# One sparse-expert layer: expert tiles in two passes that carry each token's running sum, in place of a combination stage

## The chip, the cores and the metric

The kernel runs on one core of one Trainium2 chip. The metric is the device time of one execution in microseconds (us), the median of several runs.

## The reference

A language-model block: token embedding and a causal convolution give h, attention with quantised linear layers is added, and then a mixture-of-experts layer. Only the last part is touched by the change (4096 tokens of 512 features, 8 experts of hidden size 256, a shared network of hidden size 512, two experts per token):

```python
xf = layernorm(h).reshape(-1, D)
logits = xf @ gate_w
top_logits, top_idx = jax.lax.top_k(logits, 2)
top_gates = jax.nn.softmax(top_logits, axis=-1)
gates = jnp.sum(jax.nn.one_hot(top_idx, E) * top_gates[..., None], axis=1)
hid = gelu(jnp.einsum('nd,edh->neh', xf, w1) + b1)
out_e = jnp.einsum('neh,ehd->ned', hid, w2) + b2
routed = jnp.einsum('ne,ned->nd', gates, out_e)
shared = gelu(xf @ shared_w1 + shared_b1) @ shared_w2 + shared_b2
return h + (routed + shared).reshape(B, S, D)
```

## The kernel before

The embedding and attention phase comes first, up to about 907 us. It leaves two tables in HBM: `h1_rows` (h in f32) and `x2_rows` (the normed row as two f16 terms, high and low, 2048 bytes a token). `ffn_phase` follows. Each engine has its own program there; they meet by semaphores (`until` waits for the count that belongs to a turn or tile, `link` chains VectorE's ops one behind the other). Every product is made of three f16 matmuls, high by high, high by low and low by high.

1. **Opening.** GpSimd takes a maximum over the partitions for the weight scales and does four small set-up ops (`set_up`), ScalarE and VectorE split the shared weights, SyncE loads constants and biases (L1334 to L1345).
2. **Shared turns** (`in_turns`: turn 0, a loop of six, turn 7). A turn b has 512 tokens in four tiles. TensorE: the up product in four parts (L1786), the logits (L1795), the transposes of the next turn's x (`columns`, L1767), four down products (L1815). ScalarE applies gelu and makes the high half, VectorE the low half (L1588). The down result, with h and the shared bias (added to `h1t` by GpSimd, L1400), goes to `base`, and SyncE stores it to `base_rows`. Beside this the turn scales and splits expert b's weights: VectorE takes maxima of the staged weights (L1523), `expert_scales` makes powers of two (L1567 to L1580), ScalarE the high halves (L1471) and VectorE the low halves (L1619). The second down product waits for the maxima (`e_max`), as their transpose stands before it.
3. **Routing**, once for all tokens: VectorE picks the two experts of each token (L1636 to L1643), TensorE counts them by a triangular matrix, VectorE scans, gives each choice a slot in expert order and builds one-hot matrices of the slot's lane and tile (L1681 to L1687), and TensorE multiplies these to the list of token numbers per slot.
4. **Expert tiles** (`in_steps`): both choices together fill 72 tiles of 128 slots. GpSimd copies the tile's token numbers to `now` (L1406) and gathers the rows of x, four tiles ahead (L1408). TensorE transposes (L1842), makes the up product (L1856) and the down product (L1868) of different tiles in one step. VectorE copies the tile's expert weights in two halves (`load_w`, L1711), makes the low half of the gelu result (L1717), and `rows` (L1725) writes result and bias; SyncE stores the rows to `expert_rows`.
5. **Combination**: for each of 32 token tiles GpSimd gathers the two expert rows of every token (L1430), SyncE loads `base` rows (L1375), VectorE adds both with their gates (L1748, L1751), SyncE stores the output (L1378).

## Time and profile before

| | |
|---|---|
| median of 3 runs | 1538.77 us (1537.55 to 1542.4) |
| span of the profiled execution | 1544.1 us |
| its time beside the span | not listed apart; the span lies 5.3 us above the median |
| mean granted TensorE clock | 0.864 |
| TensorE busy | 1111.7 us (72%) |
| VectorE busy | 906.6 us (59%) |
| ScalarE busy | 717.5 us (46%) |
| GpSimd busy | 424.0 us (27%) |
| moved by DMA | 194.52 MB |

In the rows, PE is TensorE's matmuls, PEld its weight loads, DVE VectorE, ACT ScalarE, POOL GpSimd and SPq the queue of SyncE. L with a number is a line of the kernel before. "out<-in" names tiles or tensors; "idle" or square brackets tell how long the engine stood idle before the op and what ended that. q0 is the queue of DMAs that GpSimd issues (all indirect ones), q1 that of SyncE.

### The profile page before, as it was taken

The page shows a single profiled execution, that of the slowest core. Times are in us where ns is not written, and L with a number is a line of the kernel's source. Part 1 is how long each engine was busy: PE and PEld are TensorE (multiplying, and loading weights), DVE is VectorE, ACT ScalarE, POOL GpSimd, SP SyncE. Part 2 cuts the span into 40 slices and gives each one's busy share as a digit, 9 for nine tenths or more (in the row PEclk, how much of TensorE's full clock was granted, in tenths as well). Part 3 has the DMA queues.
Part 4 walks back from the last instruction along what each step waited for, and adds up shares of the span by engine and source line. Part 5 has one row for each costly group of instructions (what it writes and reads, how often), then busy time and mean ns, then how long its engine had stood idle before and what let it go on. Part 6 is the DMA issues. An engine that isn't in the chain of part 4 may idle for free. (4 is left out here: it accounts for less than half of the span.)

```text
span 1544.1 us, 29810 instructions
## 1 busy us (share of the span) xinstructions
PE 1111.7 (72%) x9660; PEld 621.4 (40%) x9660; DVE 906.6 (59%) x1704; ACT 717.5 (46%) x1097; POOL 424.0 (27%) x603
## 2 busy tenths in 40 slices
PE   2266888888888888878778519899943999996000
PEld 1123344344453444434343204444423777774000
DVE  5544555765667566665553334555567788886434
ACT  1224457474665746657354314333321777774000
POOL 4062202212222131222202011212112444443664
PEclk9557989999899999999898659999976999999555
DMA  4061320524405244241521244444421555555888
GB/s 143 27 162 44 94 78 25 173 75 123 123 20 158 69 123 123 59 149 40 151 70 51 94 141 157 144 152 174 136 82 35 163 170 170 170 170 175 270 285 269
DMA packets 98115, 194.52 MB, mean 126 GB/s; under 512 B 12305, under 2 KB 35089, under 8 KB 94865
## 3 DMA queue, kind: packets, MB, share of 16 engines
q1 hardware_dynamic: 85840, 155.07, 31.6%
q0 software_dynamic: 12224, 38.81, 8.8%
q8 instruction: 29, 0.48, 0.1%
q14 instruction: 22, 0.17, 0.0%
HBM read 115.58 MB, written 77.59 MB: 125 GB/s over the span
## 5 line engine op out<-in xcount | busy, mean ns | idle before, releaser
L828 DVE TENSOR_REDUCE mx<-ps_s 128x2 f32<-128x256 f32 (+3 forms) x256 | 209.6, 819 | 139.5 <-PE ps_s L996 137.0
L630 ACT ACTIVATE pT<-ps_s,escale 128x1024 f32<-128x1024 f32 (+3 forms) x256 | 203.3, 794 | 177.6 <-PE ps_s L1024 176.8
L994 PE MATMUL ps_s<-big 96*128 96x384 f16 (+3 forms) x512 | 136.3, 318 | 61.0 <-DVE mx L828 39.0
L1022 PE MATMUL ps_s<-big 101*128 101x256 f16 (+3 forms) x512 | 138.6, 322 | 43.9 <-DMA big<-mT 22.4
L465 POOL TENSOR_TENSOR parts<-qk,parts 128x512 f16<-128x512 f32 x64 | 74.0, 1157 | 230.8 <-ACT parts L590 230.8
L1711 DVE COPY big<-f_ew 128x1024 int32 (+1 forms) x144 | 100.6, 699 | 37.1 <-PE f_ps L1856 13.1
L1856 PE MATMUL f_ps<-f_xgT,big 128*128 128x128 f16 x1728 | 109.0, 220 | 1.9 <-ACT f_xgT L1482 1.9
L1024 PE MATMUL ps_s<-maskb,identb 128*128 128x128 bf16 x512 | 107.7, 229 | 0.0
L996 PE MATMUL ps_s<-maskb,identb 128*128 128x128 bf16 x512 | 107.5, 229 | 0.0
L1868 PE MATMUL f_ps<-big,f_gp 128*128 128x512 f16 x432 | 105.0, 379 | 1.6 <-DVE f_gp L1717 1.6
L1408 POOL DMA_INDIRECT f_x2t<-x_rows,f_now x76 | 89.3, 1176 | 59.9 <-POOL f_now L1406 58.2
L994 PEld LDWEIGHTS ps_s<-big 96*128 96x128 f16 x512 | 51.7, 102 | 131.3 <-DVE mx L828 70.3
L1040 PE MATMUL ps_o<-pT,V 128*32 128x512 f32 (+3 forms) x1024 | 103.6, 479 | 0.6 <-ACT pT L630 0.6
L1856 PEld LDWEIGHTS f_ps<-f_xgT,big 128*128 128x128 f16 x1728 | 100.1, 98 | 2.6 <-issue 2.1
L1044 PE MATMUL ps_den<-pT,head_of 128*32 128x512 f32 (+3 forms) x1024 | 100.7, 468 | 0.0
L811 DVE TENSOR_TENSOR qk<-ps_f,abc 128x512 f32<-128x512 f32 x64 | 44.2, 690 | 95.7 <-PE ps_f L966 95.6
L1482 ACT COPY f_xgT<-f_ps 128x1024 f16<-128x1024 f16 x72 | 72.7, 1011 | 48.5 <-PE f_ps L1842 42.1
L1022 PEld LDWEIGHTS ps_s<-big 101*128 101x128 f16 x512 | 51.7, 102 | 92.1 <-ACT pT L630 37.2
L1815 PE MATMUL f_ps<-f_sw2p,f_gp 128*128 128x512 f16 x384 | 86.9, 379 | 1.7 <-DVE f_gp L1588 1.7
L1786 PE MATMUL f_ps<-f_xT,f_sw1p 128*128 128x512 f16 x384 | 84.2, 379 | 4.3 <-DVE f_ew L1580 3.3
L1400 POOL TENSOR_TENSOR f_h1t<-f_h1t,f_sb2r 128x512 f32<-128x512 f32 x32 | 42.3, 1353 | 163.2 <-DMA f_h1t<-h_rows 163.2
L966 PE MATMUL ps_f<-fxqT,wq 128*128 128x512 bf16 x256 | 72.8, 411 | 8.4 <-DVE qk L811 7.7
(250 smaller groups left out, 2083.3 us busy)
## 6 DMA issues: line engine op xcount, KB each, us to landing
big<-qk_rows SPq DMA_DIRECT2D x96, 256.0 KB, 5.3
expert_rows<-big SPq DMA_DIRECT2D x72, 256.0 KB, 2.0
qk_rows<-parts SPq DMA_DIRECT2D x64, 256.0 KB, 5.7
h_rows<-h SPq DMA_DIRECT2D x8, 1024.0 KB, 4.4
wstage<-h_rows SPq DMA_DIRECT2D x8, 1024.0 KB, 8.0
h_rows<-wstage SPq DMA_DIRECT2D x32, 256.0 KB, 4.3
x_rows<-x2p SPq DMA_DIRECT2D x32, 256.0 KB, 2.1
f_x2t<-x_rows SPq DMA_DIRECT2D x8, 1024.0 KB, 7.5
```

The source lines that it names most:

```text
L630: nc.scalar.activation(pT[:, k % 2, 2 * q:2 * q + 2, 0:w], ps_s2[:, :, 0:w], ACT.Exp, scale=escale[:, 0:1]).then_inc(p_ready[0], 1)
L828: nc.vector.tensor_reduce(mx[:, g % 2, i, 2 * q:2 * q + 2], ps_s1[:, :, 0:(i + 1) * P], axis=AX, op=ALU.max).then_inc(s1_read[0], 1)
L994: nc.tensor.matmul(ps_s1[:, e, 0:(i + 1) * P], QS[0:KPARTS, g, j, i * P:(i + 1) * P], KS[0:KPARTS, g, j, 0:(i + 1) * P], start=True, stop= ...
L996: last = nc.tensor.matmul(ps_s1[:, e, i * P:(i + 1) * P], identb[:, :], maskb[:, 0, :], start=False, stop=True)
L1022: nc.tensor.matmul(ps_s2[:, e, 0:w], KS[0:KPARTS + MROWS, g, j, s * P:(s + 1) * P], QS[0:KPARTS + MROWS, g, j, s * P:N], start=True, stop= ...
L1024: last = nc.tensor.matmul(ps_s2[:, e, 0:P], identb[:, :], maskb[:, 1, :], start=False, stop=True)
L1040: nc.tensor.matmul(ps_o[DH * j:DH * j + DH, s * P:N], V[:, s, (HG * g + j) * DH:(HG * g + j + 1) * DH], pT[:, k % 2, j, 0:w], start=(s == ...
L1044: last = nc.tensor.matmul(ps_den[DH * j:DH * j + DH, s * P:N], head_of[:, g, :], pT[:, k % 2, j, 0:w], start=(k == 0), stop=(k == G * NT - 1))
L1408: nc.gpsimd.indirect_dma_start(out=xg[:, z, :], out_offset=None, in_=x2_dram, in_offset=bass.IndirectOffsetOnAxis(ap=now[:, z:z + 1], axis ...
L1711: nc.vector.tensor_copy(wcur[:, z % 2, a:c], ew[:, bass.ds(expert, 1), a:c].rearrange("p o w -> p (o w)")).then_inc((c_w1, c_w2)[which][0], 1)
L1856: last = nc.tensor.matmul(PS[:, 2 + z % 2, f * P:(f + 1) * P], w1v[:, k, wa, f * P:(f + 1) * P], xgT[:, z % 2, k, xa, :], start=(m == 0), ...
L1868: last = nc.tensor.matmul(PS[:, 4 + z % 2, :], gq[:, z, f, ga_, :], w2v[:, f, wa, :], start=(m == 0), stop=(m == 3 * FE - 1))
```

## The change

- **Rows.** The tables `x2_rows`, `base_rows` and `expert_rows` go. One table `token_rows` has a row of 4224 bytes per token: half 0 is the normed row, half 1 two gates and the base row. One spare row of zeros stands for the empty slots.
- **Two passes.** First choices fill 39 tiles, second choices another 39, 78 together. A gather brings the whole row of each slot's token; ScalarE (`gates`) multiplies the slot's gate with the expert's scale, `rows` adds gate times the down result to the sum in the row, and GpSimd scatters: in pass one half 1 back to the table, in pass two the sum to the output. Empty slots of a scatter are out of bounds and dropped. A ring of 8 tiles holds the rows, gathers run 6 tiles ahead, GpSimd's part is straight code without loops.
- **Between the passes.** Tiles 39 to 43 are gathered ahead in their half 0 alone; their sums are gathered (`gather_sums`) when all scatters of pass one have landed, and `c_base` tells ScalarE. Gather 44 follows behind that.
- **Combination.** It goes, with its loads, gathers and stores.
- **Choice, gates and biases in the shared turn.** The logits of a turn come first. VectorE chooses the experts and makes the gates in between its low halves, GpSimd raises e to the difference of the logits and keeps running one-hot sums (`seen`). Expert biases and the shared bias are one more matmul of each down product, with the gates in bf16 pieces as the other operand; for this TensorE transposes `gs` and ScalarE copies the result.
- **Opening.** TensorE and VectorE wait for 16 set-up steps of GpSimd instead of four; SyncE waits for them too before the spare row and the biases.
- **Routing.** What is left: tile starts from the counts, slots, one-hots of 39 instead of 72 tiles, and token numbers in three forms (to gather, to scatter, halves).

The core of the diff:

```diff
+HALF = C + 16
...
-    x2_dram = nc.dram_tensor("x2_rows", [B * N, 2 * C], F16, kind="Internal").ap()
+    rows_dram = nc.dram_tensor("token_rows", [B * N + 1, 2 * HALF], F32, kind="Internal").ap()
...
-    TILES = 2 * TT + E_
+    HALF_TILES = TT + E_ - 1
+    TILES = 2 * HALF_TILES
...
-    D = 4
+    RING = 8
+    FULL, REST = TILES // RING, TILES % RING
+    AHEAD = 6
...
+    halves_dram = rows_dram.rearrange("n (a c) -> (n a) c", a=2)
...
+        ring = sb("f_ring", [P, RING, 2 * HALF], F32)
+        ring_all = ring[:, :, :].rearrange("p z c -> p (z c)")
+        x2t = ring_all[:, 0:NT * C].rearrange("p (i c) -> p i c", i=NT)
+        h1t = ring_all[:, NT * C:2 * NT * C].rearrange("p (i c) -> p i c", i=NT)
+        xT = ring_all[:, 2 * NT * C:3 * NT * C].bitcast(F16).rearrange("p (k a n) -> p k a n", k=KT, a=2)
+        base = ring_all[:, 3 * NT * C:3 * NT * C + NT * (HALF + 16)].rearrange("p (i c) -> p i c", i=NT)
+        B_SECOND, B_FIRST, B_ROW = 16, 17, 18
...
+            sp.wait_ge(set_up, 8 + E_)
+            for a in range(2):
+                sp.dma_start(halves_dram[2 * B * N + a:2 * B * N + a + 1, :],
+                             tsel[0:1, :, :, :].rearrange("p k m e -> p (k m e)")[:, 0:HALF]).then_inc(spare_row, 16)
+            for dst, src in ((ew[:, :, WB1:WB1 + FE].bitcast(F32), b1), (stage_b2, b2_rows), (terms[:, :], terms_in)):
...
+                sp.dma_start(rows_dram[bass.ds(b * N, N), HALF - 16:2 * HALF].rearrange("(i p) c -> p i c", p=P),
+                             base).then_inc(base_stored[0], 16)
...
-            with sp.Fori(0, TILES // D) as t:
-                for z in range(D):
-                    until(sp, c_y, D * t, z + 1)
-                    sp.dma_start(y_dram[bass.ds((D * t + z) * P, P), :], yt[:, z, :]).then_inc(c_store[z][0], 16)
-            until(sp, base_stored, B, 0)
-            with sp.Fori(0, TT // D) as t:
-                for z in range(D):
-                    until(sp, d_store[z], t, 0)
-                    sp.dma_start(bt[:, z, :], base_dram[bass.ds((D * t + z) * P, P), :]).then_inc(d_base[z][0], 16)
-                for z in range(D):
-                    until(sp, d_done[z], t, 1)
-                    sp.dma_start(out[bass.ds((D * t + z) * P, P), :], bt[:, z, :]).then_inc(d_store[z][0], 16)
...
+                until(pool, dlt_ready, b, 1)
+                nc.gpsimd.tensor_tensor(exd[:, :], ebase[:, :], dlt[:, :], ALU.pow).then_inc(exd_ready[0], 1)
+                until(pool, oh_ready, b, 1)
                 for i in range(NT):
-                    nc.gpsimd.tensor_tensor(h1t[:, i, :], h1t[:, i, :], sb2r[:, :], ALU.add).then_inc(h1b_done[0], 1)
+                    if i or not first:
+                        until(pool, seen_step, b, i)
+                    nc.gpsimd.tensor_tensor(seen[:, bass.ds(b * NT + i + 1, 1), :, :], seen[:, bass.ds(b * NT + i, 1), :, :],
+                                            oh[:, bass.ds(b * NT + i, 1), :, :], ALU.add).then_inc(seen_step[0], 1)
...
+            def gather(n):
+                t, z = n // RING, n % RING
+                if t:
+                    pool.wait_ge(c_store[z][0], 16 * t)
+                if split(n):
+                    nc.gpsimd.indirect_dma_start(
+                        out=ring[:, z, 0:HALF], out_offset=None, in_=halves_dram,
+                        in_offset=bass.IndirectOffsetOnAxis(ap=half_i[:, 0, n - HALF_TILES:n - HALF_TILES + 1], axis=0)
+                    ).then_inc(c_gather[z][0], 16)
...
+            def scatter(n):
+                z = n % RING
+                pool.wait_ge(c_y[0], n + 2)
+                if n < HALF_TILES:
+                    nc.gpsimd.indirect_dma_start(
+                        out=halves_dram, out_offset=bass.IndirectOffsetOnAxis(ap=to_i[:, n:n + 1], axis=0),
+                        in_=ring[:, z, HALF - 1:2 * HALF - 1], in_offset=None,
+                        bounds_check=2 * B * N - 1, oob_is_err=False).then_inc(c_store[z][0], 16)
...
+            pool.wait_ge(tokens_ready, 1)
+            pool.wait_ge(base_stored[0], 16 * B + 1)
+            for n in range(AHEAD):
+                gather(n)
+            for n in range(TILES):
+                scatter(n)
+                if n == HALF_TILES - 1:
+                    for z in range(RING):
+                        pool.wait_ge(c_store[z][0], 16 * ((HALF_TILES - z + RING - 1) // RING))
+                    for m in range(n + 1, n + AHEAD):
+                        gather_sums(m)
+                    for m in range(AHEAD - 1):
+                        pool.wait_ge(c_sums[m], 16)
+                        pool.sem_inc(c_base[0], 1)
+                if n + AHEAD < TILES:
+                    gather(n + AHEAD)
...
+            def gates(t, z):
+                expert = act.value_load(texp_i[0:1, bass.ds(RING * t + z, 1)], min_val=0, max_val=E_ - 1)
+                until(act, c_base, RING * t, z + 1)
+                until(act, c_gather[z], t, 16)
+                nc.scalar.activation(gw[:, z:z + 1], ring[:, z, HALF + 1:HALF + 2], ACT.Copy,
+                                     scale=ew[:, bass.ds(expert, 1), WYDN].bitcast(F32)).then_inc(c_gate[0], 1)
...
+            def biases():
+                first, second = gp[:, FS - 1, 0, :].bitcast(BF16), gp[:, FS - 1, 1, :].bitcast(BF16)
+                link(nc.vector.tensor_scalar(stage_b2, stage_b2, wup[:, 1:2], None, ALU.mult))
+                link(nc.vector.tensor_copy(first, stage_b2))
...
+            def choose(b, k, step):
+                src = (L, L2)[k]
+                one = oh[:, bass.ds(b * NT, NT), k, :]
+                step(nc.vector.tensor_reduce(v12[:, k, :], src[:, :, :], axis=AX, op=ALU.max))
+                step(nc.vector.tensor_tensor(same[:, :, :], src[:, :, :], per_expert(v12[:, k, :]), ALU.is_equal))
+                step(nc.vector.tensor_tensor(same[:, :, :], same[:, :, :], prior[:, :].unsqueeze(1).to_broadcast([P, NT, E_]),
+                                             ALU.mult))
+                step(nc.vector.tensor_reduce(m12[:, k, :], same[:, :, :], axis=AX, op=ALU.max))
+                step(nc.vector.tensor_tensor(one, same[:, :, :], per_expert(m12[:, k, :]), ALU.is_equal))
+                if k == 0:
+                    step(nc.vector.scalar_tensor_tensor(L2[:, :, :], one, MASKED, L[:, :, :], ALU.mult, ALU.add))
...
+                choose(b, 0, step)
+                lows(0)
+                choose(b, 1, step)
+                nc.vector.tensor_tensor(dlt[:, :], v12[:, 1, :], v12[:, 0, :], ALU.subtract).then_inc(dlt_ready[0], 1)
+                dve.sem_inc(oh_ready[0], 1)
+                lows(1)
+                gates(b, step, first)
+                lows(2)
+                gate_pieces(b, step)
+                lows(3)
...
-            with dve.Fori(0, TT // D) as t:
-                for z in range(D):
-                    until(dve, d_gather[z], t, 32)
-                    until(dve, d_base[z], t, 16)
-                    nc.vector.scalar_tensor_tensor(bt[:, z, :], yg[:, z, 0, :], gate[:, 0, bass.ds(D * t + z, 1)],
-                                                   bt[:, z, :], ALU.mult, ALU.add).then_inc(d_acc[0], 1)
-                    until(dve, d_acc, D * t, z + 1)
-                    nc.vector.scalar_tensor_tensor(bt[:, z, :], yg[:, z, 1, :], gate[:, 1, bass.ds(D * t + z, 1)],
-                                                   bt[:, z, :], ALU.mult, ALU.add).then_inc(d_done[z][0], 1)
...
+                until(pe, gs_ready, b, 1)
+                for half in range(2):
+                    last = nc.tensor.transpose(PS[:, 4, 384:512].bitcast(BF16)[:, half * P:(half + 1) * P],
+                                               gs[:, 2 * half:2 * half + 2, :].rearrange("p i c -> p (i c)"), identb[:, :])
+                last.then_inc(gT_done[0], 1)
...
+                    until(pe, gT_ready, b, 1)
+                    p0 = P // 2 * (i % 2)
+                    nc.tensor.matmul(PS[:, 6 + i % 2, :], gT[p0:p0 + PAIRED, i // 2, :], b2s[p0:p0 + PAIRED, :], start=False,
+                                     stop=True).then_inc(down_done[0], 1)
...
+                until(dve, c_down, RING * t, z + 1)
+                until(dve, c_gate, RING * t, z + 1)
+                nc.vector.scalar_tensor_tensor(ring[:, z, HALF + 1:HALF + 1 + C], PS[:, 4 + z % 2, :], gw[:, z:z + 1],
+                                               ring[:, z, HALF + 2:HALF + 2 + C], ALU.mult, ALU.add).then_inc(c_y[0], 1)
```

## Rows read from the trace of the kernel before

**Rows 1.** The page's slices of the span, in tenths busy.

```profile
PE   2266888888888888878778519899943999996000
```

**Rows 2.** Windows: per stretch busy us (operations) by engine, TensorE clock, DMA share, GB/s.

```profile
core 0: us, PE busy (x) PEld busy (x) DVE busy (x) ACT busy (x) POOL busy (x), PEclk, DMA share, GB/s
1215.00:1400.00 185.00, 185.00 (x2284) 142.21 (x2281) 152.23 (x241) 139.49 (x241) 82.89 (x120) 1.00 0.53 170
...
1427.00:1544.00 117.00, 0.00 (x0) 0.00 (x0) 47.23 (x64) 0.00 (x0) 68.74 (x91) 0.50 0.84 273
```

**Rows 3.** Chain of waits, shared turns: start us, us, what.

```profile
928.58 10.54 PE f_ps L1786 x48
...
954.63 10.53 PE f_ps L1786 x48
...
1114.36 10.53 PE f_ps L1786 x48
```

**Rows 4.** Chain of waits, expert tiles 60 apart.

```profile
1223.25 1.34 PE f_ps L1856 x24
...
1408.25 1.34 PE f_ps L1856 x24
```

**Rows 5.** Chain of waits, the last expert row.

```profile
1418.08 0.76 DVE big L1725
```

**Rows 6.** Timeline of the opening.

```profile
908.71 0.67 SPq L1345 DMA_DIRECT2D f_ew<-in_b  x1
...
923.72 0.14 POOL L1389 IOTA f_part<- 128x1 f32 x1 [11.15 <-issue]
```

**Rows 7.** Timeline from the last expert weights through the routing.

```profile
1140.76 2.48 DVE L1619 SCALAR_TENSOR_TENSOR f_ew<-big,f_eup,f_ew 128x1024 f16<-128x1024 f32 x2 [1.49 <-ACT f_ew L1471]
...
1148.49 0.19 DVE L1643 TENSOR_TENSOR f_dlt<-f_v 128x32 f32<-128x32 f32 x1
...
1159.38 4.42 DVE L1681 TENSOR_TENSOR big<-f_lanesb,f_lohi 128x4096 bf16<-128x4096 bf16 x1
1163.73 2.55 DVE L1684 TENSOR_TENSOR big<-f_lanesb,f_lohi 128x2304 bf16<-128x2304 bf16 x1
```

**Rows 8.** Combination gathers, issue to landing.

```profile
DMA to landing us min/median/max: 3.4/5.1/7.1
```

**Rows 9.** Groups by form, 1215 to 1400 us, VectorE's weight copy.

```profile
L1711 DVE COPY big<-f_ew 128x1024 int32 x60 | 41.7, 695 | 16.4 <-issue 9.7 <-PE f_ps L1856 6.6
```

**Rows 10.** Line L1408, the gathers of the expert tiles.

```profile
L1408 POOL DMA_INDIRECT f_x2t<-x_rows,f_now x76: 967/1166/1340, 1185.6 to 1409.5; - x76
```

**Rows 11.** Timeline of GpSimd in the combination.

```profile
1423.86 0.95 POOL L1430 DMA_INDIRECT f_ew<-expert_rows,f_now  x1 [0.30 <-issue]
```

**Rows 12.** DMA queues, 1215 to 1400 us: packets, MB, share of 16 engines.

```profile
q0 software_dynamic: 4763, 15.63, 30.2%
q1 hardware_dynamic: 8640, 15.73, 22.6%
```

**Rows 13.** Timeline of the third shared turn and the scales before it.

```profile
979.27 0.15 DVE L1567 COPY f_eall<-f_ps 128x3 f32<-128x3 f32 x1
...
981.68 0.16 DVE L1580 TENSOR_TENSOR f_ew<-f_ehdn,f_edown 128x1 f32 x1
...
981.89 10.53 PE L1786 MATMUL f_ps<-f_xT,f_sw1p 128*128 128x512 f16 x48 [0.74 <-DVE f_ew L1580]
...
984.38 2.48 DVE L1619 SCALAR_TENSOR_TENSOR f_ew<-big,f_eup,f_ew 128x1024 f32 x2 [1.84 <-ACT f_ew L1471]
...
999.76 2.75 PE L1815 MATMUL f_ps<-f_sw2p,f_gp 128*128 128x512 f16 x12
```

**Rows 14.** Groups by form of GpSimd, whole span.

```profile
L459 POOL TENSOR_TENSOR frstd<-fvare,neghalf 128x4 f32<-128x4 f32 x8 | 9.1, 1141 | 80.3 <-DVE fvare L750 80.3
...
L434 POOL MEMSET mm<- 128x512 f16 x1 | 0.5, 516 | 0.0
```

**Rows 15.** DMA issues: KB, median us to landing.

```profile
f_ew<-in_b SPq DMA_DIRECT2D x1, 8.0 KB, 5.7
```

More of the change, by code:

```diff
@@ L1437, in _ @@
+            for z in range(RING):
+                pool.wait_ge(c_store[z][0], 16 * ((TILES - z + RING - 1) // RING))
+                pool.wait_ge(c_gather[z][0], 16 * ((TILES - z + RING - 1) // RING))
         @block.scalar
@@ new lines, in gates @@
+            def gates(b, step, first):
+                until(dve, exd_ready, b, 1)
+                step(nc.vector.tensor_scalar(gden[:, :], exd[:, :], 1.0, None, ALU.add))
+                step(nc.vector.reciprocal(gate[:, 0, :], gden[:, :]))
+                step(nc.vector.tensor_tensor(gate[:, 1, :], exd[:, :], gate[:, 0, :], ALU.mult))
+                if not first:
+                    until(dve, base_stored, b, 0)
+                nc.vector.tensor_copy(base[:, :, B_FIRST], gate[:, 0, :])
+                nc.vector.tensor_copy(base[:, :, B_SECOND], gate[:, 1, :])
@@ L1582, in turn, with step, lows @@
             def turn(b, first, last):
                 row = ew[:, bass.ds(b, 1), :].rearrange("p o w -> p (o w)")
-                if first:
-                    columns(0)
-                for f in range(FS):
+                n = [0]
+                def step(ins):
+                    n[0] += 1
+                    ins.then_inc(g_step[0], 1)
+                    until(dve, g_step, b, n[0])
+                def lows(f):
                     until(dve, ghi_done, b, f + 1)
@@ L1775, in turn @@
                 until(pe, xT_odd, b, 2)
+                for i in range(NT):
+                    m = 0
+                    for k in range(KT):
+                        for xa, wa in PAIRS:
+                            last = nc.tensor.matmul(PS[:, 0, i * E_:(i + 1) * E_], xT[:, k, xa, i * P:(i + 1) * P],
+                                                    gwp[:, k, wa, :], start=(m == 0), stop=(m == 3 * KT - 1))
+                            m += 1
+                last.then_inc(lg_done[0], 1)
                 if not first:
@@ L1789, in turn @@
                     last.then_inc(up_done[0], 1)
+                if not last_turn:
+                    until(pe, lg_read, b, 1)
+                    columns(b + 1)
                 until(pe, gelu_done, b, 3)
-                for i in range(NT):
-                    m = 0
-                    for k in range(KT):
-                        for xa, wa in PAIRS:
-                            last = nc.tensor.matmul(PS[:, 4, P + i * E_:P + (i + 1) * E_], xT[:, k, xa, i * P:(i + 1) * P],
-                                                    gwp[:, k, wa, :], start=(m == 0), stop=(m == 3 * KT - 1))
-                            m += 1
-                last.then_inc(lg_done[0], 1)
-                if not last_turn:
-                    columns(b + 1)
+                until(pe, gs_ready, b, 1)
[3 more added lines that the diff above has]
+                last.then_inc(gT_done[0], 1)
                 until(pe, glo_done, b, FS)
+                if first:
+                    pe.wait_ge(b2_ready, 1)
                 for i in range(NT):
@@ L1826, in _ @@
             for m in range(2 * TT):
                 if m % TT == 0:
[L1828 to L1832 removed]
+                    pe.wait_ge(hot, 1 + m // TT)
+                at = m // TT * 2 * HALF_TILES
@@ L1871, in down, with step @@
                 last.then_inc(c_down[0], 1)
-            def step(t, k, first, last):
-                if not last or k + 2 < D:
+            def step(t, k, end):
+                if k + 2 < end:
                     turn(*tile(t, k + 2))
-                if k >= -1 and (not last or k + 1 < D):
-                    up(*tile(t, k + 1), k < 1)
+                if k >= -1 and k + 1 < end:
+                    up(*tile(t, k + 1), isinstance(t, int) and t == 0 and k < 1)
                 if k >= 1:
```

488 lines of the change are left out of this document (248 added, 240 removed).

## The prediction

> **What bounds the kernel now.** I read the page's slices first: TensorE is at 8 to 9 tenths through the shared turns and the expert tiles, drops between them, and is at 0 in the last three slices [rows 1]. So the end is no stage of matmuls, and what it costs is read from the windows: from 1427 us on TensorE does nothing, VectorE is busy 47 of 117 us, and the DMA engines carry 273 GB/s at a share of 0.84 [rows 2]. That is the combination. The chain of waits then gives the cadences. Up products of the shared turns begin at 928.58, at 954.63 and then every (1114.36 - 954.63)/6 = 26.62 us [rows 3]. An expert tile takes (1408.25 - 1223.25)/60 = 3.083 us [rows 4]; TensorE is busy all of it, VectorE 82%, ScalarE 75% [rows 2]. The last expert row starts at 1418.08 and ends at 1418.84 [rows 5]. The opening, in which TensorE waits for GpSimd's set-up (from 923.7), and the routing behind the last weights (from 1140.76 + 2.48 = 1143.24) leave TensorE idle too [rows 6, 7].
>
> The profile's span is 1544.1 us and the median of the runs 1538.8, 5.3 less. I work out a difference on the span and take it off the median.
>
> **A. Combination removed.** It is the time from 1418.8 to 1544.1, 125.3 us [rows 5]. In its place stands one scatter behind the last row. No scatter is in this trace; the nearest are the indirect gathers of the combination, 3.4 to 7.1 us from issue to landing, median 5.1 [rows 8]. With little ahead of it I take 4.0, and 0.3 each before and behind: 4.6. **-120.7** (bounds -121.3 to -117.6).
>
> **B. Expert tiles.** 39 tiles in each pass, 78 for 72: 6 x 3.083 = **+18.5**, if TensorE still sets the pace. Per tile:
> - TensorE has the same 8 transposes, 24 and 6 matmuls.
> - VectorE has the same two weight copies, low part and row; one register load less, one wait for the gate more.
> - ScalarE gains one 128x1 activation with its expert load, about 0.2 us (a 128x32 op of VectorE is 0.19 [rows 7]) of the 0.76 it has free [rows 2].
> - GpSimd loses a copy and its loop registers and gains a second indirect DMA. A gather takes 0.97 to 1.34 us, middle 1.17, beside the weight copies [rows 10]; behind the tiles it is 0.95 with 0.30 before it [rows 11]. Two are 2 x (1.17 + 0.3) = 2.94 of 3.083. Hidden, barely.
> - The DMA engines: q0 took 30.2% of 185 us for 60 gathers, 0.93 us each; a row of 4224 bytes for 2048 makes 1.92. SyncE's 60 stores took 22.6%, 0.70 each [rows 12]; a scatter of which 18% of the lanes fall out of bounds is 0.59 by them, and 0.96 by the gathers with nothing dropped. Sum 2.5 to 2.9 of 3.083. Hidden, barely.
>
> I keep 3.083, as gathers are issued six tiles ahead. On GpSimd the question is VectorE's copies, 0.70 us twice a tile [rows 9]: a gather beside them is stretched by 0.37 at most, not by their whole length. The Trainium skill, "SBUF — State Buffer", its box on DVE blocking DMA, says that GpSimd cannot write descriptors while VectorE runs such a copy, and gives about 3.1 us against 0.62 alone. The trace here has 1.17 against 0.95, so a small part of that. With the page's 3.1 for each of two, a tile would be 6.2 us and my sum 243 us higher.
>
> **C. The seam between the passes.** Behind row 38 its scatter starts (0.3) and lands (5); GpSimd issues five gathers of sums at 1.25 each (6.2), waits for the last (3.1 more), gives the leave, and only then issues gather 44, which lands 5 later: 19.6 us. TensorE, two steps on at 3.08 less the 0.9 of the row, would have wanted tile 44 at 5.3. The loss is 14.3, and with the clock to come back **+15**. Bounds: 9, with landings of 3.4 and tile 44 hardly late, to 20 with 7.1 [rows 8].
>
> **D. Shared turns.** VectorE gains 27 small ops per turn (choice, gates, pieces); GpSimd changes four hidden adds for a power (1.14 us [rows 14]) and four small sums. The loop's scale chain does 14 ops in 2.6 us [rows 13], 0.19 each; a linked 128x32 op is 0.23 [rows 7], and with loop registers 0.3: 6.2 to 8 us in all. Where do they lie? A turn now begins with the logits, ahead of the up product. VectorE is in the low halves of the last expert's weights until 5.1 (984.38 + 2.48 is 5.0 behind the up product at 981.89 [rows 13]). Then scale and first choice to 7.4, low part 0 to 8.1, second choice to 9.9, low part 1, the power, gates to 12.4, low part 2, pieces to 15.4, low part 3 to 16.1, where ScalarE and TensorE alone would allow 14.3. Then x columns 1.3, weight maxima 2.5: 19.9. TensorE's second down product waits for these, as it does now at 999.76 [rows 13]. Three down products, each with a bias matmul, 3 x (2.75 + 0.3): the turn ends at 29.1. With 0.23 per op it ends at 27.4. I take 28.5: 6 x (28.5 - 26.62) = +11.3. First turn, straight code, 27.5 for 26.05: +1.5. Last turn to the end of its weights 32.1 for 1143.24 - 1114.36 = 28.9: +3.2. Bounds for the eight: +6 to +28.
>
> **E. Opening.** TensorE now waits for 16 set-up steps. The memset of 2176 columns is 2.2 us (0.52 per 512 [rows 14]), the small ones some 1.5: GpSimd is through 3.7 us later, at 927.9. Only then does SyncE issue two spare rows, b1, biases and terms, 0.65 each (b1 went out at 908.71 before, hidden [rows 6]), and VectorE waits for all of it before its first columns. They are issued by 930.9 and land up to 5.7 later [rows 15]. I take 933.5; columns to 934.8, logits at 934.9 where the up product stood at 928.6: **+6.3** (bounds 4 to 10). The 8 bias ops (4 us) lie beside the first up products. Turns and opening: +16.0 + 6.3 = **+22.3**.
>
> **F. Routing.** From the end of the weights, 1143.24, to the first one-hot, 1159.38, are 16.1 us [rows 7]. Left of that are 10 tiny ops (1.6), three of 512 columns (2.2) and five of 64 (1.2): 5.0, so -11.1. The place one-hots shrink from 72 to 39 columns; two ops of 2.55 [rows 7] and a shorter one save about 2.5 per half: -5.0. The token numbers take 12 ops for 3: +2.1. The first gather is twice as long, +0.7, with no copy ahead, -0.5. **-13.8** (bounds -17 to -11).
>
> **Sum.** -120.7 + 18.5 + 15 + 22.3 - 13.8 = -78.7: a span of 1465.4, a time of 1538.8 - 78.7 = **1460 us**.
>
> **Rivals.**
> 1. *The transfers set the tile's pace.* For: 2.5 to 2.9 us of engine time a tile, and the combination, with two queues, was at 0.84 on the mean [rows 2]. 2.9/0.84 = 3.4, 78 x 0.35 = +27: 1487. GpSimd with its longest gather, 2 x (1.34 + 0.3) = 3.28, gives +15: 1475. Against: both need their worst row all the time. Chance 0.20.
> 2. *GpSimd is locked out during every weight copy.* 2 x (0.95 + 0.3) + 2 x 0.7 = 3.9 us a tile, 78 x 0.82 = +64: 1524. Against: 1.17 and not 1.65 in the rows. Chance 0.06. This is the mechanism of the page named above; the trace disagrees with its size.
> 3. *Slower than before: an indirect DMA costs GpSimd more with longer rows or with a bounds check.* No row shows a scatter, or a row over 2 KB. It decides from 78.7/78 = 1.01 us more a tile, when the two together need 4.1. Twice 0.97 for each makes 2 x (1.94 + 0.3) = 4.48, +1.40 x 78 = +109: 1569. Against: 0.95 us is 7 ns for a row of the list; that leaves little that length could double. Chance 0.06.
> 4. *Cheaper turns and seam.* Turns of 27.2 us and landings of 3.4: -10 and -6: 1444. It needs VectorE's small ops to fit into its waits. Chance 0.13.
>
> **How the numbers follow.** The forecast, 1447 to 1474, has 0.55. The range takes in rivals 4 and 1 and the bounds of C, D and E: 1436 to 1502. Outside are rivals 2 and 3 and thin ends, below 0.2. Less than 0.3% (4.6 us) can't be told from no change here. Faster: 0.55 + 0.20 + 0.13 + 0.06 = 0.94, less 0.02 for a tile pace past rival 2: 0.92. Slower 0.07, same 0.01.
>
> **What the profile after would show.** A: no end stretch with TensorE at 0. B: up products 3.08 us apart away from the seam, a DMA share of 0.8 to 0.9, indirect DMAs near 1.2. If tiles are 3.3 or more apart: a gather that landed late beside full DMA engines is rival 1, a GpSimd always busy rival 2 or 3. C: one hole of 14 us midway, ended by gather 44. D: loop turns 28.5 apart, the second down product waiting for the maxima. E: the first up product near 936. F: 32 us from the last weights to the first expert transpose. It would be wrong above all through the tile's pace: 0.1 us there is 7.8 us.

## The result, and the profile after

The changed kernel takes 1493.7 us (median of four runs, 1488.1 to 1499.7), the kernel before beside it 1540.6: ratio 0.970, interval 0.967 to 0.973. It is faster and inside the range, but by 47 us, not by the 79 of the forecast. The profiled execution took 1488.09 us, with a span of 1486.2.

The slices of the span, as in [rows 1], with the granted clock and the DMA share:

```profile
PE   2266878888788888888787633999996489977896
...
PEclk9566999999999999999989756999998599999999
DMA  4052132532415335053430224335433267646663
```

The empty end of [rows 1] is gone; there is a dip in the middle of the tiles, and pass two is not at 9 all along. I cut both spans at the same events. The first load of the FFN stands at 894.8 us, at 906.9 before. What lies ahead of it is attention, which the diff doesn't touch, and in the twelve profiled executions of this kernel and its variants below it took 894.8 to 906.9: the 12 us are no part of the change and are left out.

| stage, us | before | after | change | predicted |
|---|---|---|---|---|
| E: first load of the FFN to the first product of turn 0 | 21.7 | 23.2 | +1.5 | +6.3 |
| D: eight turns, to the last expert weights | 214.7 | 227.2 | +12.5 | +16.0 |
| F: routing, to the first expert transposes | 46.7 | 31.6 | -15.1 | -13.8 |
| B + C: 78 tiles and the seam, to the end of the last row | 228.9 | 299.3 | +70.4 | +33.5 |
| A: from there to the end of the span | 125.3 | 10.2 | -115.1 | -120.7 |
| sum | 637.2 | 591.4 | -45.8 | -78.7 |

Of the 33 us that are missing, the tiles took 36.9 and the end 5.6; opening, turns and routing gave 9.6 back. The tiles in windows, with the columns of [rows 2], before and after the seam:

```profile
1215.00:1300.00 85.00, 77.82 (x909) 54.65 (x907) 60.68 (x97) 60.30 (x120) 49.46 (x48) 1.00 0.69 218
1350.00:1380.00 30.00, 26.48 (x308) 18.64 (x306) 21.06 (x35) 21.35 (x43) 17.99 (x18) 1.00 0.67 213
```

TensorE was busy all of such a window before; now it is idle for 7 of 85 us. And nothing else is full: VectorE 71%, ScalarE 71%, GpSimd 58%, the DMA engines 0.69. An idle first engine with no full second one points to a round of latencies that sets the pace. The chain of waits shows the round (start us, us, what):

```profile
1230.80 4.35 DMA f_ring<-token_rows,f_from_i
...
1235.20 0.62 PE f_ps L1966 x8
1235.82 1.34 PE f_ps L1981 x24
1237.16 1.31 PE f_ps L1993 x6
...
1238.49 0.76 DVE f_ring L1845
...
1240.08 1.02 POOL token_rows L1456
...
1241.40 4.54 DMA f_ring<-token_rows,f_from_i
```

From one gather to the next on the chain are 1241.40 - 1230.80 = 10.6 us: a landing, the transposes, the up and down products, the row, 0.8 until GpSimd has seen it, the scatter, 0.3, and the next gather. These are not neighbouring tiles. In one step TensorE transposes tile k+2, does the up products of k+1 and the down product of k-1. The gather of n+6 is issued behind the scatter of n, and its transposes stand in front of the down product of n+3. So a round takes the kernel from row n to row n+3 only: 10.6 / 3 = 3.53 us per tile, and rows 5 to 37 of pass one came 3.53 apart on the mean. What the trace says of the line with the whole gathers, over both passes:

```profile
L1439 POOL DMA_INDIRECT f_ring<-token_rows,f_from_i x73: 937/971/1712, 1171.6 to 1461.3; - x73
...
  PEld f_ps L1966: 63.0, 64
  PE f_ps L1966: 40.8, 50
...
DMA to landing us min/median/max: 4.2/4.4/6.5
```

In most tiles TensorE waited for a gather (its matmuls 50 times in 73, its weight loads 64 times), while GpSimd needed 0.97 us for one, where [rows 11] have 0.95. The seam, on GpSimd (timeline, with idle time and releaser), and the hole that it leaves on TensorE:

```profile
1324.78 1.01 POOL L1456 DMA_INDIRECT token_rows<-f_ring,f_to_i  x1 [1.12 <-DVE f_ring L1845]
1327.79 0.97 POOL L1446 DMA_INDIRECT f_ring<-token_rows,f_half_i  x1 [1.99 <-DMA token_rows<-f_ring,f_to_i]
...
1332.82 1.25 POOL L1446 DMA_INDIRECT f_ring<-token_rows,f_half_i  x1 [0.30 <-DMA f_ring<-token_rows,f_half_i]
1338.18 1.40 POOL L1439 DMA_INDIRECT f_ring<-token_rows,f_from_i  x1 [4.10 <-DVE f_ring L1845]
```

```profile
1332.71 2.74 PE L1981 MATMUL f_ps<-f_xgT,big 128*128 128x128 f16 x24 [5.58 <-ACT f_xgT L1533]
...
1343.12 1.03 PE L1966 MATMUL f_ps<-f_ident,f_ring 128*128 128x128 f16 x8 [6.13 <-DMA f_ring<-token_rows,f_from_i]
1343.95 2.52 PE L1981 MATMUL f_ps<-f_xgT,big 128*128 128x128 f16 x24
```

There are two holes and not the one of the forecast. The first, 5.6 us up to 1332.7, is the wait for the first running sums: ScalarE makes no gate for row 39 until they have landed, and its copy for TensorE's next products stands behind that gate. The second, from 1337 to 1343, is ended by gather 44, as forecast. Rows 38 to 41 came 8.59, 5.26 and 10.77 us apart, 15.4 over three tiles at 3.08. The end of the chain of waits, against [rows 5]:

```profile
1475.18 0.93 POOL out_h L1461
1476.11 0.73 issue
1476.84 0.98 POOL out_h L1461
```

The last row ends at 1476.0, the last scatter is issued at 1476.8 and lands 2.1 us later; then 7.3 us pass without an instruction or a packet until 1486.2. The opening (chain of waits), against [rows 6]:

```profile
901.30 6.98 issue
908.28 0.14 POOL f_part L1399
...
909.54 1.85 POOL f_ring L1407
911.39 0.46 POOL f_prior L1409 x8
...
913.89 2.55 DMA f_terms<-in_terms_in
...
917.96 1.05 PE f_ps L1888 x36
```

The set-up takes 3.6 us (908.28 to 911.85) where it took 0.5, so it adds 3.1 for the 3.7 of the forecast. But it begins 4.1 us sooner after the all-reduce of the maxima (the timeline has 7.05 us of idle time, not the 11.15 of [rows 6]), and the last constants land 4.6 us behind the set-up.

### The profile page after: what moved, and what is told of

It reads as the page before. It is cut to its first block and busy times, and to the rows that moved or that the text cites. A ratio compares the mean times of both kernels' runs of the same rounds, so it can differ in the third digit from the quotient of the medians.

```text
span 1486.2 us, 29613 instructions
## 1 busy us (share of the span) xinstructions
PE 1142.4 (77%) x9889; PEld 630.0 (42%) x9937; DVE 900.0 (61%) x1851; ACT 746.8 (50%) x1204; POOL 399.8 (27%) x536
## 3 DMA queue, kind: packets, MB, share of 16 engines
q0 software_dynamic: 18576, 61.33, 13.1%
## 5 line engine op out<-in xcount | busy, mean ns | idle before, releaser
L1023 PE MATMUL ps_s<-big 101*128 101x256 f16 (+3 forms) x512 | 134.8, 315 | 43.6 <-DMA big<-mT 22.1
L1832 DVE COPY big<-f_ew 128x1024 int32 (+1 forms) x156 | 109.5, 702 | 39.3 <-issue 24.9
L1981 PE MATMUL f_ps<-f_xgT,big 128*128 128x128 f16 x1872 | 121.6, 223 | 6.1 <-ACT f_xgT L1533 6.1
L1993 PE MATMUL f_ps<-big,f_gp 128*128 128x512 f16 x468 | 114.9, 382 | 0.9 <-DVE f_gp L1838 0.9
L1981 PEld LDWEIGHTS f_ps<-f_xgT,big 128*128 128x128 f16 x1872 | 112.0, 100 | 6.7 <-issue 6.4
L1533 ACT COPY f_xgT<-f_ps 128x1024 f16<-128x1024 f16 x78 | 78.1, 1001 | 52.0 <-PE f_ps L1966 51.1
L1845 DVE SCALAR_TENSOR_TENSOR f_ring<-f_ps,f_gw,f_ring 128x512 f32<-128x512 f32 x78 | 58.6, 751 | 66.5 <-PE f_ps L1993 60.6
L1439 POOL DMA_INDIRECT f_ring<-token_rows,f_from_i x73 | 73.7, 1009 | 73.1 <-DVE f_to_i L1822 47.3
L1902 PE MATMUL f_ps<-f_ring,f_sw1p 128*128 128x512 f16 x384 | 85.8, 384 | 0.0
L1966 PE MATMUL f_ps<-f_ident,f_ring 128*128 128x128 f16 x624 | 49.5, 223 | 41.7 <-DMA f_ring<-token_rows,f_from_i 40.8
```

Of the source, the lines that this page charges most:

```text
L1023: nc.tensor.matmul(ps_s2[:, e, 0:w], KS[0:KPARTS + MROWS, g, j, s * P:(s + 1) * P], QS[0:KPARTS + MROWS, g, j, s * P:N], start=True, stop= ...
L1832: nc.vector.tensor_copy(wcur[:, z % 2, a:c], ew[:, bass.ds(expert, 1), a:c].rearrange("p o w -> p (o w)")).then_inc((c_w1, c_w2)[which][0], 1)
L1902: last = nc.tensor.matmul(PS[:, 4 + f % 2, :], sw1p[:, k, wa, f * P:(f + 1) * P], xT[:, k, xa, :], start=(m == 0), stop=(m == 3 * KT - 1))
L1981: last = nc.tensor.matmul(PS[:, 2 + z % 2, f * P:(f + 1) * P], w1v[:, k, wa, f * P:(f + 1) * P], xgT[:, z % 2, k, xa, :], start=(m == 0), ...
L1993: last = nc.tensor.matmul(PS[:, 4 + z % 2, :], gq[:, z % 4, f, ga_, :], w2v[:, f, wa, :], start=(m == 0), stop=(m == 3 * FE - 1))
```

## Experiments

A row here is VectorE's operation of a tile's row, by its start, in the one profiled execution of each kernel; the ratio is of the medians of all runs. "Steady" is the mean distance of rows 5 to 37 and of rows 45 to 73; "seam" is rows 37 to 45 less eight tiles at 3.08.

| kernel | steady, us | seam | rows 0 to 77 | ratio to before |
|---|---|---|---|---|
| changed kernel (6 ahead, 8 buffers) | 3.53 / 3.71 | 17.2 | 287.2 | 0.970 (0.967 to 0.973) |
| 5 ahead | 6.10 / 6.39 | 35.6 | 479.1 | 1.094 (1.091 to 1.097) |
| 7 ahead | 3.24 / 3.22 | 13.2 | 257.4 | 0.955 (0.951 to 0.958) |
| 7 ahead, longer rows | 3.68 / 3.56 | 14.4 | 283.6 | 0.971 (0.968 to 0.973) |
| 7 ahead, early half gather | 3.26 / 3.33 | 11.3 | 258.6 | 0.949 (0.944 to 0.953) |
| the same, waits for sums one by one | 3.26 / 3.16 | 8.9 | 251.0 | 0.946 (0.940 to 0.951) |
| 7 ahead, 12 buffers | 3.10 / 3.14 | 13.1 | 249.8 | 0.944 (0.939 to 0.949) |
| 9 ahead, 12 buffers, both at the seam | 3.085 / 3.09 | 8.2 | 242.8 | 0.938 (0.934 to 0.943) |

**Seven tiles ahead.**

```diff
-    AHEAD = 6
+    AHEAD = 7
```

> The changed kernel with the gathers issued seven tiles ahead of the tile that is scattered, in place of six. Theory 1 (a loop of latencies: row n, scatter n, gather n+6, its landing, transposes of tile n+6, which stand in TensorE's order in front of row n+3, so that three tiles take the 10.6 us of one round, 3.55 each): the round then has four tiles to cover it, 10.6 / 4 = 2.65 us, which is under the 3.083 us of work that TensorE had per tile before; so 3.08 to 3.15 us per tile, up products that no longer wait for a gather, and about 33 us less than the changed kernel: ratio to the kernel before 0.945 to 0.955, some 1461 us. Theory 2 (the DMA engines, or the one queue of indirect transfers, or GpSimd's instructions set 3.55 us): the pace stays at 3.5 to 3.6 us and the time at 1490 to 1497 us.

1467.2 us. The steady pace fell from 3.53 to 3.24, with the same bytes and instructions; the DMA share rose to 0.77. Theory 2 is out. But 3.08 was not reached. A chain of waits of this kernel shows a longer round:

```profile
1247.34 0.76 DVE f_ring L1845
...
1248.38 1.54 POOL f_ring L1439
...
1250.23 0.72 POOL token_rows L1456
...
1251.72 4.97 DMA f_ring<-token_rows,f_from_i
```

The next row on this chain starts at 1260.0: 12.7 us over four tiles, 3.17 each, where I had counted 10.6. Two terms are longer. The gather lands 4.97 us after its issue; the median rose from 4.4 to 4.9. And the scatter of the row starts 2.1 us behind it in place of 0.8, as a gather that was late itself stands ahead of it on GpSimd. That one took 1.54 us, beside two weight copies of VectorE. The median of the gathers rose from 0.97 to 1.21 by their place: by the timelines some 60 of 72 now ran beside a copy (median 1.25), the others took 0.97; in the changed kernel a dozen of 73 did. So a round counted at the slow pace was too short for the fast one. What made the gathers late, twelve buffers show below.

**Five tiles ahead.**

```diff
-    AHEAD = 6
+    AHEAD = 5
```

> The changed kernel with the gathers issued five tiles ahead. Theory 1: one round of 10.6 us then covers two tiles, 5.3 us per tile, 1.75 us more on each of some 70 tiles that run in the steady stage: about +120 us, some 1615 us, and a DMA share in the tile stage that falls from 0.69 to about 0.46. Theory 2: bytes and instructions are the same, so 3.5 to 3.6 us per tile and 1490 to 1500 us.

1683.1 us: worse than theory 1 said, and in its direction. Rows came in pairs, 3.08 and some 9 us apart, so the round over two tiles is 12.2 us on the mean and not 10.6. The chain says why:

```profile
1302.40 4.01 DMA f_ring<-token_rows,f_from_i
...
1306.46 1.03 PE f_ps L1966 x8
1307.49 2.26 PE f_ps L1981 x24
1309.75 1.31 PE f_ps L1993 x6
```

Transposes and up products took 1.03 and 2.26 us where they were 0.62 and 1.34. From 1200 to 1400 us the granted clock was 0.82 of full on the mean, where it was 1.00 with six ahead: TensorE ran parts of each round at 1.2 GHz behind its idle time. The wait made the matmuls on its own chain slower: +1.75 us a tile was expected, +2.57 measured.

**Longer rows.** Seven ahead; the main line of the diff beside that:

```diff
-HALF = C + 16
+HALF = C + 144
```

> Seven tiles ahead, and every half of a row 128 columns longer, so that a gather moves 5248 B of a row in place of 4224 and a scatter of pass one 2624 in place of 2112; the added columns are not used. The arithmetic is the same. The DMA engines were busy 0.69 of 3.55 us, 2.45 us per tile; 24% more is 3.04 us. Theory 1: the engines are then just about as long per tile as TensorE (3.08), so that the pace is 3.1 to 3.4 us and the time 0 to 20 us over the kernel with seven ahead. Theory 2 with the DMA engines as the bound: 3.55 x 1.24 = 4.4 us per tile, about +65 us on the changed kernel. If the pace stays at 3.08, the margin of the transfers is larger than the share of busy time says.

1492.1 us, 25 more than with seven ahead. Steady 3.68 us: above theory 1's range, below theory 2's 4.4. 24% more bytes cost 0.44 us a tile though the DMA share only came to 0.82:

```profile
1215.00:1300.00 85.00, 74.20 (x887) 53.66 (x885) 59.36 (x93) 59.70 (x116) 52.33 (x47) 1.00 0.82 263
```

Gathers now landed in 6.1 us and scatters in 5.1 (4.3 and 3.0 in this window of the changed kernel), and the gathers, which need the buffer of a tile just stored, stood 43.5 us in all behind scatters' landings. So with eight buffers the added bytes came back as latency; a DMA share of 0.82 is no bound by itself, as the next run shows. As an estimate, these rows at 3.08 us a tile would need a share of 0.82 x 3.68 / 3.08 = 0.98. So rival 1's resource is close for longer rows, though it isn't what set 3.53. No run has longer rows with twelve buffers.

**Twelve buffers.** The part of the diff beside six joined semaphores:

```diff
-    RING = 8
+    RING = 12
```

> Seven tiles ahead with twelve buffers for rows in place of eight; six semaphores are joined with others to make room. With eight buffers, a gather seven tiles ahead waits for the store of the tile before the one just scattered, whose landing took 3 to 5 us; the mean pace there is 3.215 us, not 3.083. Theory 1 (that wait is what is left over 3.083): 3.08 to 3.12 us per tile, 7 us less than the kernel with seven ahead and eight buffers. Rival (the transfers themselves land late by turns, at a DMA share of 0.77): the pace stays at 3.17 to 3.25 us and the time within 3 us.

3.10 us in pass one and 3.14 in pass two; 1459.4 us. In the window TensorE had no idle time, at a DMA share of 0.82:

```profile
1215.00:1300.00 85.00, 85.00 (x1048) 65.10 (x1046) 70.09 (x111) 69.45 (x139) 56.49 (x55) 1.00 0.82 252
```

The rival is out: the wait for a buffer was what was left. Gathers landed later than with eight buffers (5.3 against 4.9 in this window) without harm, and GpSimd's median for one was 0.97 again, at a higher DMA share.

**Early half gather at the seam.** The call is moved ahead of the wait for the stores:

```diff
                 if n == HALF_TILES - 1:
+                    gather(n + AHEAD)
...
-                if n + AHEAD < TILES:
+                if n + AHEAD < TILES and n != HALF_TILES - 1:
```

> Seven tiles ahead, and at the seam one thing moved: the half gather of tile 45 (its activations) is issued right after the last scatter of pass one, while its landing is awaited, in place of a whole gather after all running sums have landed; its running sum follows as a seventh gather of sums. With seven ahead the seam has rows 38 to 42 at 8.5, 6.3, 3.3 and 7.5 us, and the 7.5 is TensorE waiting for gather 45, issued 16 us after row 38. Theory 1 (the late gather causes that stall): 7.5 becomes 3.1 to 3.6, 4 us less in all, so that the seam costs about 9 us in place of 13. Rival (the seam's time is the landing of the stores and sums, and any gather ahead of them only delays them): row 39 comes 1 to 1.3 us later, and the sum of the four steps stays within 1 us of 25.6.

Rows 39 to 43 came 6.26, 3.12, 3.08 and 5.36 us apart, for 6.27, 3.30, 7.48 and 3.08: the stall of 7.48 went, and 2.3 us of it came back one tile later, where TensorE waited for gather 46. GpSimd had issued that one at 1338.23 only, behind 3.87 us of waiting for the last sums. The seam fell from 13.2 to 11.3, half the expectation. Rows 0 to 77 took no less, since the steady pace of pass two was 3.33 here.

**Waits for sums one by one.** `admit` waits for one tile's sums and tells ScalarE. Against the kernel before it:

```diff
+                if n > HALF_TILES and n + 1 < TILES:
+                    admit(n + 1)
                 scatter(n)
...
-                    for m in range(AHEAD):
-                        pool.wait_ge(c_sums[m], 16)
-                        pool.sem_inc(c_base[0], 1)
+                    admit(HALF_TILES)
+                    admit(HALF_TILES + 1)
```

> As the kernel before it, and GpSimd no longer waits for all seven running sums before it goes on: it waits for two, and for each further one ahead of the scatter that comes one tile earlier. With seven ahead its next gather stood 4.17 us behind that wait. Theory 1: the scatter of tile 39 and the gathers of 46 and 47 are issued 4 us earlier; as the gathers then have that much more lead, a stall of TensorE there goes: 0 to 3 us less than the kernel with the early half gather, and no more than 10 us over the steady pace for the whole seam. Rival: the gathers were in time anyway and the difference is within 1 us.

The seam is 8.9 us, and the scatter follows the last gather of sums with no wait (timeline of GpSimd):

```profile
1325.00 0.95 POOL L1447 DMA_INDIRECT f_ring<-token_rows,f_half_i  x1 [0.30 <-issue]
1326.25 1.01 POOL L1468 DMA_INDIRECT out_h<-f_ring,f_to_i  x1 [0.30 <-issue]
```

Rows 0 to 77 took 7.6 us less than in the run before, but only 2.4 of it is the seam; most of the rest is the pace of pass two, 3.16 for 3.33, which the edit doesn't touch (3.22 with seven ahead alone).

What is left of the seam is the last row's scatter, its landing and the landing of the first sums (8.52 us between rows 38 and 39), and TensorE's slower clock behind it.

**Nine ahead, twelve buffers, both at the seam.** The edits above together, with `AHEAD = 9`.

> Twelve buffers, nine tiles ahead, and both changes at the seam. Theory 1 (what is left is jitter of landings, which more lead takes up): 3.08 to 3.10 us per tile, 8 to 10 us less in the 76 tile steps than with seven ahead and eight buffers, and 4 to 7 us less at the seam: about 1450 to 1455 us where the kernel with seven ahead takes 1467. Rival (GpSimd, whose two instructions and gaps are 2.6 to 2.9 us of each 3.08, or the DMA engines, hold the pace however far ahead the gathers are): 3.2 us per tile and only the seam's 4 to 7 us.

1447.3 us, ratio 0.938: better than both kernels, by 6.2% and 3.2%. Theory 1 holds; the pace is 3.085 and TensorE is busy all of the window, in pass two as well:

```profile
1215.00:1300.00 85.00, 85.00 (x1044) 65.05 (x1042) 70.15 (x111) 69.23 (x138) 57.24 (x55) 1.00 0.77 244
1345.00:1420.00 75.00, 75.00 (x926) 57.62 (x924) 61.42 (x98) 60.80 (x122) 58.85 (x49) 1.00 0.82 258
```

From the first expert transposes to the end of the last row are 254.8 us, +26.0 on before, where B + C said +33.5.

**First choice twice.**

```diff
                 choose(b, 0, step)
+                choose(b, 0, step)
                 lows(0)
```

> The changed kernel with the first choice of each shared turn (six chained VectorE instructions, about 1.7 us in a turn) done twice; the second time writes the same values. Theory 1 (the chain on VectorE down to the maxima sets the length of a turn, so that the choice moved into the turns costs its own length): each of the eight turns 1.5 to 1.9 us longer, 12 to 15 us in all, 1506 to 1509 us. Theory 2 (the choice is hidden beside the up products on TensorE, and something else made the turns longer): 0 to 3 us.

From the end of one expert's weights to the next, a turn took 29.61 us on the mean for 27.71: +1.90, 13.3 over seven turns. The time is 1502.2 us, and the ratio (0.976, 0.973 to 0.979) is 0.7% higher. Theory 1. The six operations are 1.35 us on the chain, and turns at the full clock were 28.9 long, 1.3 more than before; the rest is the clock, at 1.00 in a short turn and 0.94 in a long one:

```profile
975.80:1004.40 28.60, 26.15 (x185) 12.76 (x183) 19.47 (x64) 10.37 (x13) 2.90 (x5) 1.00 0.43 149
1004.40:1034.90 30.50, 28.17 (x187) 13.54 (x188) 19.65 (x67) 10.37 (x13) 2.90 (x5) 0.94 0.40 140
```

**No bias pieces.**

```diff
-                for k in range(2):
-                    ins = nc.vector.scalar_tensor_tensor(part_of[:, k, :, :], ...
...
+                dve.sem_inc(gs_ready[0], 1)
```

> The changed kernel without the nine VectorE instructions in each shared turn that make the six bias terms of each token's gates (the biases of the experts are then not added; the matmul with them stays). They stand on VectorE in front of the maxima of the next weights, for which the transposes of the second down product wait, and take 2.2 us there. Theory 1 (that chain sets the length of a turn): the turn falls from 27.7 to 25.2 to 25.7 us, 16 to 20 us in all. Rival (something else is late next, as the 26.62 us of the kernel before without this chain suggest): 26.3 to 27.0 us, 5 to 10 us in all; with no gain at all if the chain is hidden.

The loop turn fell from 27.67 to 27.12 us, 2.7 us over seven turns; the ratio is 0.967 (0.963 to 0.970), not to be told from that of the changed kernel. Theory 1 falls, and the rival's figure was still too hopeful. The chain of waits in such a turn shows what is next:

```profile
1036.41 1.29 PE f_ps L1876 x48
1037.70 10.39 PE f_ps L1890 x48
1048.12 0.79 ACT f_act L1510
1048.93 0.73 ACT f_gp L1514
...
1050.36 0.70 DVE f_ring L1632 x2
...
1051.56 2.09 DVE f_emax L1584 x2
```

It is TensorE's own chain: logits, up products, the last GELU, columns, maxima, the second down product. The small VectorE operations are 0.55 us longer than it. Taking them away gains 0.55, adding 1.35 costs all of it: the two chains are nearly level.

**The 2 MB load put back.**

```diff
             load_x2(0)
+            sp.dma_start(b2r[:, :, :].rearrange("p e n -> p (e n)"),
+                         b2_rows[0:E_, :].rearrange("(a e) n -> a (e n)", a=1).to_broadcast([P, E_ * C])).then_inc(b1_loaded, 16)
```

> The changed kernel with the 2 MB load that it did away with put back: the expert biases to every partition, into a tile that nothing reads, issued on the same queue at the same place (behind the first load of rows). In the kernel before, GpSimd stood 11.15 us between the all-reduce of the maxima and its next instruction, with no packet of code loading to see; in nine executions without the load it stood 6.86 to 7.61 us. Theory 1 (the load holds up what GpSimd waits for): the idle time goes back to 10.5 to 11.5 us, and with it the start of the first turn, whose constants are loaded behind GpSimd's set-up: 3.5 to 4.5 us more from the first load of the stage to the first logits (23.15 to about 27.2). This would be the part of the opening that the prediction counted and that did not come. Rival (the shorter idle time is due to other code): 7 us and no change.

GpSimd's next instruction behind the all-reduce (timeline):

```profile
914.23 0.14 POOL L1402 IOTA f_part<- 128x1 f32 x1 [8.90 <-issue]
```

GpSimd stood 8.90 us, outside the 6.86 to 7.61 of the kernels without the load, but not 11.15. The opening took 25.2 us, 2.1 more than in the changed kernel; eleven executions without the load lie between 22.9 and 24.1. So the load is about half of the 4.1 us. The other half is open, but the load did not stand at the same moment. It was issued 4.3 us ahead of the all-reduce here (900.65 and 904.95) and 2.1 us ahead in the kernel before (910.11 and 912.18), and landed 9.8 and 10.4 us after its issue. So it reached 5.1 us beyond the end of the all-reduce here and 7.9 us there. These 2.8 us could be the 2.25 that are missing; no run puts the load at that moment.

**Last scatters left out.**

```diff
-                scatter(n)
+                if n < TILES - 5:
+                    scatter(n)
```

> The changed kernel with the scatters of its last five tiles left out (these rows are not written to the output). From the end of the last row to the end of the span there were 10.2 us, of which the last scatter and its landing explain 3.3 to 4; then 6 to 7 us pass without an instruction or a packet. In the kernel before 2.6 us passed behind the last addition, with the last indirect transfer issued 10 us before the end. Theory 1 (it is the end of an indirect transfer on GpSimd that the span waits for, some 6 us beyond its landing): with the last scatter 10 us earlier the span ends 1 to 4 us behind the last row. Theory 2 (a fixed close of the program): 6 to 7 us remain.

The last row, in the timeline of this kernel, whose span is 1480.2 us:

```profile
1479.20 0.75 DVE L1846 SCALAR_TENSOR_TENSOR f_ring<-f_ps,f_gw,f_ring 128x512 f32<-128x512 f32 x1 [0.91 <-PE f_ps L1994]
```

The last row ends at 1479.95 and the span at 1480.2: 0.25 us in place of 10.2. This kernel ran once only, but 0.25 stands against 10.1 to 11.1 in the eleven others of the new code. A fixed close of the program, theory 2, is out. Theory 1 holds in kind: the span waits for an end of the last indirect transfer that lies well beyond its landing. In the changed kernel it ends 9.36 us after the start of that transfer, and in eight other kernels with eight buffers 9.3 to 9.5 (9.8 and 10.3 with twelve). Here the last one starts 12.5 us before the end of the span, early enough. What GpSimd or its queue does in the last 7 us no row shows.

## Why the prediction was right in sign and off in size

**B, the step that failed.** "I keep 3.083, as gathers are issued six tiles ahead." I worked out the load of each engine (GpSimd 2.94 us, the DMA engines 2.5 to 2.9 of 3.083) and counted the lead from gather to scatter. But the order within TensorE's step takes three of the six away, and the round through row, scatter, gather and transposes is 10.6 us, so it needed four tiles (10.6 / 3.083 = 3.4). Most of its terms stood before me: landings of 5.1 [rows 8], indirect DMAs of 1.17 [rows 10], an up product of 1.34 [rows 4]. Measured: 3.53, and with a lead of nine 3.085, so 3.083 was right for the work. I also held that a wrong pace could only be a matter of resources: rivals 1 to 3 all named a full or a locked engine. None of them set the pace: one constant, with the same bytes and instructions, moved it from 6.1 over 3.53 to 3.24, and the DMA share was 0.69, not the 0.8 to 0.9 that I had named. Rival 1's 1487 us was nearly the time that came, by another mechanism. My range reached to 1502 for its sake and for the bounds of C, D and E, so that the result lies in it was luck: nothing in the range stood for the round.

The page that I weighed, the Trainium skill's "SBUF — State Buffer", gives its 3.1 us beside a VectorE copy, against 0.62 alone, in the section "A bandwidth-pool intuition that's wrong (but worth ruling out)". By the timelines all 39 scatters of pass one ran beside a weight copy here and took 1.06 us in the median, 1.47 at most, and the gathers, which mostly missed the copies, 0.97. So the trace after disagrees with the page's size as [rows 10] did. But my 0.37 us at most for a gather beside copies was too low: single ones took up to 1.71, and with seven ahead the median of those beside a copy was 1.25. Rival 3 (a scatter, or longer rows, dearer to generate) fell with the same numbers.

**C** was right in size, 15.4 for 15, and in the path that ended last, the one to gather 44. It came as two holes and not one. The first, 5.6 us, is the wait for the first sums, which I had left out as a wait of TensorE; it is most of the 8.2 to 8.9 us that stayed when the late gather was out of the way. The scatter's landing was shorter (2.1 for 5), and the clock took some of it back: up products of 2.74 and 2.52 us for 1.34.

**A** was mis-sized: 10.2 us behind the last row for 4.6. The 5.6 are the end of the last indirect transfer, which I took to be its landing. The kernel before had its last one 9.5 us before its end and filled these with its last additions and stores, whose packets ran until 1543.2 of 1544.1. So that time lay behind other work there, and the changed kernel has none left to put before it.

**D** was right in mechanism: the second down product waits for the maxima, which come late behind the small operations. The size was 12.5 for 16.0: the loop turn is 27.67, between my 27.4 at 0.23 us an operation and my 28.5, and the first turn took 28.8 for my 27.5. I had not seen how near TensorE's own chain lies.

**E** was mis-sized: +1.5 for +6.3. The set-up added 3.1 for 3.7, and the constants landed 4.6 us behind it for my 5.6 (933.5 - 927.9). The greater part is that GpSimd began its set-up 4.1 us sooner behind the all-reduce; what I missed is that the removed load of 2 MB had held it up, which is shown for 2 of the 4.1 us. Against that the all-reduce itself began 0.75 us later behind the first load.

**F** was right: -15.1 for -13.8, with 31.6 us to the first transposes for my 32.

## What to carry to other kernels

Before trusting "issued n tiles ahead", walk the round from one issue to the next through every engine, count by how many tiles it advances in each engine's program order, and divide. Take each latency at the rate wanted, not at the present one, and give one or two tiles more than the quotient, with buffers to match: a gather that waits for its buffer is late however far ahead it stands. Where all other engines have 30 to 40% free, as here, and the first still waits for a transfer, look at the lead before the work. Keep the last indirect transfer away from the end of the program where the order of work allows it.

## What the runs showed of the hardware

- A span that ends on an indirect transfer ended 9.3 to 9.5 us after the transfer's start with eight buffers, in the changed kernel 7.3 us after its landing. With five scatters fewer (one execution) the span ended 0.25 us behind the last VectorE operation.
- Gathers of 128 rows of 4224 bytes landed later where the DMA engines were busier: from 1215 to 1300 us in 4.3 us at DMA shares of 0.39 and 0.69, 4.9 at 0.77 and 5.3 at 0.82; rows of 5248 bytes in 6.1 at 0.82.
- A gather on GpSimd took 0.97 us with no weight copy of VectorE beside it, at a DMA share of 0.69 as at 0.82. Beside a copy of 0.70 us the median was 1.25 with seven ahead, the most 1.71 in the changed kernel.
- From the end of a row on VectorE to the start of the scatter that waits for it, 0.8 us pass on GpSimd (1239.25 to 1240.08).
- TensorE's clock makes idle time dearer. With five tiles ahead the granted clock was 0.82 of full from 1200 to 1400 us, and matmuls at 1.2 GHz helped to make the round 12.2 us. With 1.35 us more on VectorE's chain, shared turns that kept the full clock grew by 1.3 us, those at 0.94 by 2.4, all by 1.90 on the mean.
- Between the all-reduce of the maxima and GpSimd's next instruction 6.9 to 7.6 us pass, 8.9 with a 2 MB load on the DMA engines at that time, and 11.15 in the kernel before.
